# Attention scores from two 64-row halves of the array, with queries as two f16 parts and no shift rows

### Which function is being tuned?

```python
def attn(x, w_qkv, w_proj, q_gamma, q_beta, k_gamma, k_beta):
    B, S, C = x.shape                                    # 2, 2048, 256
    qkv = (x @ w_qkv).reshape(B, S, 3, 16, 16).transpose(2, 0, 3, 1, 4)
    q, k, v = qkv[0], qkv[1], qkv[2]
    q = layernorm(q, q_gamma, q_beta)                    # over the 16 of a head
    k = layernorm(k, k_gamma, k_beta)
    logits = einsum('bhsd,bhtd->bhst', q, k) / sqrt(16)
    out = einsum('bhst,bhtd->bhsd', softmax(logits), v)
    return out.transpose(0, 2, 1, 3).reshape(B, S, C) @ w_proj

x = x + layernorm(attn(layernorm(x), ...))
x = x + layernorm(moe(layernorm(x), ...))                # top 2 of 8 experts, and a shared one
```

### What was edited?

Queries become two f16 parts, both sides scaled by 2^8, and the scale is undone in the exponential. A score is then four products of parts, 64 rows; the inputs of a head lie twice in the 128 rows, with the first 512 queries of each 1024 in the lower 64 rows and the other 512 in the upper 64, and the two score matmuls of a step use one half each. The shift rows, their store, and the third part of the queries are gone. The bound is worked out in setup, and loaded by all engines ahead of the projection. Where it is large, a path of its own (`general_projection`, `true_maxima`, `general_attention`: the functions of before under new names) does its own projection and attention, and then the ordinary ones run too, with their result put aside; with these inputs it is jumped over.

```diff
-SAFE = 11.0
+SAFE = 60.0
+SCALE = 2.0 ** 8
+LOGIT = 1.0 / (SCALE * SCALE * DH ** 0.5)
...
 # setup, vector: the bound from the gains and biases, in place of their scaling
+            gbf = sb["gbf"]
+            gq, bq, gk, bk = (gb[:, i, :] for i in range(4))
+            for i, (u, w) in enumerate(((gq, gk), (gq, bk), (bq, gk), (bq, bk))):
+                v.tensor_tensor(gs[:, i, :], u, w, ALU.mult)
+            link(v.tensor_scalar(gbf[:], gb[:], SCALE, None, ALU.mult))
...
+            link(v.scalar_tensor_tensor(sb["guard"][:], a[:, 8:9], 0.5, a[:, 9:10], ALU.mult, ALU.max))
+            link(v.tensor_scalar(sb["ordinary"][:], sb["guard"][:], SAFE, None, ALU.is_le))
...
 # project_qkv
-        QP = [sbuf(f"QP{i}", [P, 3, KD, GT1], BF16) for i in range(2)]
+        QP = [sbuf(f"QP{i}", [P, 2, KD, GT1], F16) for i in range(2)]
...
-                for m in range(KD):
-                    ins = nc.scalar.activation(KP[s][:, 0, m], Y[1][:, m], ACT.Identity, bias=bcol[:, 1:2],
-                                               accum_out=ksum[:, m, bass.ds(g, 1)])
-                ins.then_inc(k_hi, 1)
+                nc.scalar.activation(KP[s][:, 0], Y[1][:], ACT.Identity, bias=bcol[:, 1:2]).then_inc(k_hi, 1)
...
-                v.scalar_tensor_tensor(rest[:], Y[0][:], bcol[:, 0:1], QP[s][:, 0], ALU.add,
-                                       ALU.subtract).then_inc(rest_done, 1)
+                v.scalar_tensor_tensor(QP[s][:, 1], Y[0][:], bcol[:, 0:1], QP[s][:, 0], ALU.add,
+                                       ALU.subtract).then_inc(q_lo, 1)
...
-            def q_middle(r, s):
-                g = r * STEPS + s
-                v.wait_ge(rest_done, g + 1)
-                v.tensor_copy(QP[s][:, 1], rest[:]).then_inc(q_mid, 1)
-
-            def q_low(r, s):
-                g = r * STEPS + s
-                v.wait_ge(q_mid, g + 1)
-                v.tensor_tensor(QP[s][:, 2], rest[:], QP[s][:, 1], ALU.subtract).then_inc(q_lo, 1)
...
-            link(v.memset(shift[:], 0.0))
-            v.tensor_scalar(shift[:, 0, :], shift[:, 0, :], fin[0:B * H, 12:13], None,
-                            ALU.add).then_inc(shift_ready, 1)
...
-            sp.wait_ge(shift_ready, 1)
-            sp.dma_start(dr["SH"].rearrange("i b n -> b i n"), shift[:]).then_inc(shift_stored, 16)
-            sp.wait_ge(shift_stored, 16)
...
+SIDE = 4 * DH
+HALF_LOADS = 16
+
+def load_halves(sp, dr, bh, Q, K, loaded):
+    b, h = bh // H, bh % H
+    qv = dr["QT"].rearrange("(i h d) (b c j n) -> h b i j d c n", h=H, d=DH, b=B, c=HALVES, j=2)
+    kv = dr["KT"].rearrange("(i h d) (b n) -> h b i d n", h=H, d=DH, n=S)
+    for j in range(2):
+        for u in range(4):
+            rows = slice(j * SIDE + u * DH, j * SIDE + (u + 1) * DH)
+            sp.dma_start(Q[rows, :].rearrange("p (c n) -> p c n", c=HALVES), qv[h, b, u % 2, j]).then_inc(loaded, 16)
+            sp.dma_start(K[rows, :], kv[h, b, u // 2]).then_inc(loaded, 16)
...
 # attention
-        Q = [sbuf(f"Q{i}", [CROWS, S], BF16) for i in range(2)]
-        K = [sbuf(f"K{i}", [CROWS, S], F16) for i in range(2)]
+        Q = [sbuf(f"Q{i}", [P, HALVES * QC], F16) for i in range(2)]
+        K = [sbuf(f"K{i}", [P, S], F16) for i in range(2)]
...
-                load_head(sp, dr, bh, Q[s], K[s], loaded[s])
-                sp.dma_start(Q[s][PAIR:CROWS, :], dr["SH"][:, bh, :]).then_inc(loaded[s], 16)
+                load_halves(sp, dr, bh, Q[s], K[s], loaded[s])
...
                 for j in range(2):
-                    ins = pe.matmul(sc[SC[s]][:, j * QC:(j + 1) * QC], K[head][:, k * P:(k + 1) * P],
-                                    Q[head][:, (2 * c + j) * QC:(2 * c + j + 1) * QC], start=True, stop=True)
+                    rows = slice(j * SIDE, (j + 1) * SIDE)
+                    ins = pe.matmul(sc[SC[s]][:, j * QC:(j + 1) * QC], K[head][rows, k * P:(k + 1) * P],
+                                    Q[head][rows, c * QC:(c + 1) * QC], start=True, stop=True)
...
-                nc.scalar.activation(pr[s % NP][:], sc[SC[s]][:], ACT.Exp).then_inc(exp_done, 1)
+                nc.scalar.activation(pr[s % NP][:], sc[SC[s]][:], ACT.Exp,
+                                     scale=LOGIT).then_inc(exp_done, 1)
...
-            for i in range(2):
-                v.memset(K[i][PAIR:CROWS, :], 1.0).then_inc(ones, 1)
+            ordinary = v.value_load(sb["ordinary"][0:1, 0:1], min_val=0, max_val=1)
...
+                kept = sb["O"][:, bass.ds((g + 1) * HALVES * ordinary, HALVES)]
+                ins = v.tensor_copy(kept.rearrange("p c j q d -> p q (c j) d"),
+                                    turned[s // GS].rearrange("p q (i d) -> p q i d", d=VZ)[:, :, :, 0:VU])
...
 # build
             setup(nc, dr, sb)
+            safe = int(np.float32(SAFE).view(np.int32))
+            bound = nc.values_load(sb["guard"][0:1, 0:1].bitcast(I32))
+            with nc.If(bound > safe):
+                sems = {name: nc.alloc_semaphore("g_" + name) for name in GENERAL_SEMS + MAXIMA_SEMS}
+                general_projection(nc, dr, sb, sems)
+                true_maxima(nc, dr, sb, [sems[name] for name in MAXIMA_SEMS])
+                general_attention(nc, dr, sb, sems)
+                nc.clear_and_free_semaphores(list(sems.values()))
+                all_cleared(nc)
             project_qkv(nc, dr, sb)
-        safe = int(np.float32(SAFE).view(np.int32))
-        bound = nc.values_load(sb["guard"][0:1, 0:1].bitcast(I32))
...
-            with nc.If(bound > safe):
-                true_maxima(nc, dr, sb, sems)
...
         attention(nc, dr, sb)
```

More of the change, by code:

```diff
@@ L408, in high, with _, norm_x, variances @@
                 act.wait_ge(mult_done, 2 * g + 2)
+                nc.scalar.activation(KP[s][:, 0], Y[1][:], ACT.Identity, bias=bcol[:, 1:2]).then_inc(k_hi, 1)
+            act.wait_ge(ones_set, 4)
+            pipelined(act, ROUNDS, STEPS, [(3, roots), (1, take_x), (4, high), (2, take_qk), (2, take_v)], peel=3)
+        @block.vector
+        def _(v):
+            for i in range(2):
+                v.tensor_copy(brow[:, i].rearrange("p (h d) -> p h d", d=DH),
+                              sb["gbf"][:, 2 * i + 1, :].unsqueeze(1).to_broadcast([P, P // DH, DH])
+                              ).then_inc(biases, 1)
+            for i in range(2):
+                v.memset(V32[i][:], 0.0).then_inc(ones_set, 1)
+            v.wait_ge(ones_set, 2)
+            for i in range(2):
+                v.memset(V32[i][:, :, :, DH:VU], 1.0).then_inc(ones_set, 1)
+            v.wait_ge(bias_turned, 1)
+            v.tensor_copy(bcol[:], RS[0][:, :, 0]).then_inc(biases, 1)
+            nl = Link(v, newton, 4)
+            def norm_x(r, s):
+                g = r * STEPS + s
+                wait(v, xT_psum, g - 1)
+                for t in range(G1):
+                    tile = bass.ds(g * G1 + t, 1)
+                    ins = v.tensor_scalar(xn[:, s, t, :], sb["x"][:, g * G1 + t, :], sb["mv"][:, tile, 0],
+                                          sb["rs"][:, tile], ALU.subtract, ALU.mult)
+                ins.then_inc(xn_ready, 1)
+            def variances(r, s):
+                g = r * STEPS + s
+                v.wait_ge(var_psum, g + 1)
+                wait(v, hr_ready, g)
+                v.tensor_scalar(hv[:], VAR[:], EPS, None, ALU.add).then_inc(hv_done, 1)
+            def deviations(r, s):
+                g = r * STEPS + s
+                nl.start(g)
+                v.wait_ge(hv_done, g + 1)
+                v.wait_ge(root_done, g + 1)
+                nl(v.reciprocal(hy[:], root[:, s]))
+                nl(v.tensor_tensor(ht[:], hy[:], hy[:], ALU.mult))
+                nl(v.tensor_tensor(ht[:], ht[:], hv[:], ALU.mult))
+                nl(v.tensor_scalar(ht[:], ht[:], -0.5, 1.5, ALU.mult, ALU.add))
+                wait(v, rs_psum, 2 * (g - 1))
+                v.tensor_tensor(hr[:, s], hy[:], ht[:], ALU.mult).then_inc(hr_ready, 1)
+                v.wait_ge(hr_ready, g + 1)
+            def multiply(r, s):
+                g = r * STEPS + s
+                for h, used in ((0, q_lo), (1, k_lo)):
+                    v.wait_ge(rs_psum, 2 * g + h + 1)
+                    wait(v, used, g)
+                    v.tensor_tensor(Y[h][:], C[s][h][:], RS[h][:], ALU.mult).then_inc(mult_done, 1)
+            def low(r, s):
+                g = r * STEPS + s
+                v.wait_ge(q_hi, g + 1)
+                v.scalar_tensor_tensor(QP[s][:, 1], Y[0][:], bcol[:, 0:1], QP[s][:, 0], ALU.add,
+                                       ALU.subtract).then_inc(q_lo, 1)
+                v.wait_ge(k_hi, g + 1)
+                v.scalar_tensor_tensor(KP[s][:, 1], Y[1][:], bcol[:, 1:2], KP[s][:, 0], ALU.add,
+                                       ALU.subtract).then_inc(k_lo, 1)
+            pipelined(v, ROUNDS, STEPS, [(3, variances), (0, norm_x), (4, multiply), (3, deviations),
+                                         (4, low)], peel=3)
@@ new lines, in _, with store_v32, store_qk @@
+        @block.gpsimd
```

(312 more changed lines are left out.)

101 lines of the change are left out of this document (43 added, 58 removed).

### What did one profiled run look like?

How to read it: one execution, slowest core, us unless ns; L and a number is a source line. 1 busy time by engine, 2 the same in 40 slices (tenths; PEclk the granted TensorE clock), 3 DMA queues, 4 the chain that set the end, 5 groups by cost and what they waited for, 6 DMA issues and landing times. The chain is left out here.

```text
span 1997.9 us, 31665 instructions
## 1 busy us (share of the span) xinstructions
PE 1857.2 (93%) x9784; PEld 808.7 (40%) x9785; DVE 500.8 (25%) x1394; ACT 1301.9 (65%) x1638; POOL 195.5 (10%) x333
## 2 busy tenths in 40 slices
PE   3993999999999999999999998569999999999994
PEld 2882222222222222222222224455666666666652
DVE  6996000000000000000000002755511121111188
ACT  1662999999999999999999995323322222222241
POOL 0000000000000000000000000211122222221273
PEclk9996999999999999999999998769999999999997
DMA  3443111111010111101010104113111111111253
GB/s 127 141 143 117 30 29 36 37 27 43 21 43 21 43 30 33 39 25 43 21 43 22 42 21 174 58 43 143 43 45 45 47 43 47 44 45 47 74 164 109
DMA packets 115207, 117.22 MB, mean 59 GB/s; under 512 B 45976, under 2 KB 96416, under 8 KB 115168
## 3 DMA queue, kind: packets, MB, share of 16 engines
q1 hardware_dynamic: 107344, 94.20, 15.1%
q0 software_dynamic: 7824, 22.55, 3.7%
HBM read 77.51 MB, written 39.19 MB: 58 GB/s over the span
## 5 line engine op out<-in xcount | busy, mean ns | idle before, releaser
L778 ACT ACTIVATE pr<-sc 128x1024 f32<-128x1024 f32 x1024 | 990.0, 1021 | 44.1 <-PE sc L739 31.2
L739 PE MATMUL sc<-Q,K 99*128 99x512 bf16 x2048 | 540.4, 383 | 28.9 <-DMA V<-VF 26.7
L755 PE MATMUL acc<-pr,V 128*32 128x512 f32 x4096 | 545.2, 605 | 0.0
L739 PEld LDWEIGHTS sc<-Q,K 99*128 99x128 f16 x2048 | 156.3, 98 | 577.5 <-ACT pr L778 441.3
L794 DVE COPY acc_sb<-acc 128x512 f32<-128x512 f32 x32 | 22.1, 691 | 924.0 <-PE acc L755 924.0
L1376 PE MATMUL Y<-W,hT 128*128 (+1 forms) x832 | 198.7, 382 | 1.6 <-DVE O L1475 1.1
L1352 PE MATMUL GP<-W,xsT 128*128 (+1 forms) x416 | 197.6, 598 | 0.0
L1356 PE MATMUL UP<-W,xsT 128*128 (+1 forms) x416 | 196.0, 593 | 0.0
L1428 ACT ACTIVATE hT<-HT 128x512 f32<-128x512 f32 x104 | 62.1, 597 | 164.0 <-PE HT L1365 164.0
L755 PEld LDWEIGHTS acc<-pr,V 128*32 128x32 f32 x4096 | 80.8, 108 | 217.4 <-ACT pr L778 163.1
L1376 PEld LDWEIGHTS Y<-W,hT 128*128 128x128 f32 x832 | 151.1, 192 | 19.3 <-issue 2.9
(11 more groups left out here) (209 smaller groups left out, 1111.1 us busy)
## 6 DMA issues: line engine op xcount, KB each, us to landing
Q<-QT SPq DMA_DIRECT2D x192, 64.0 KB
K<-KT SPq DMA_DIRECT2D x192, 64.0 KB
YS<-ys SPq DMA_DIRECT2D x88, 128.0 KB, 1.7
VF<-V SPq DMA_DIRECT2D x16, 512.0 KB, 3.2
V<-VF SPq DMA_DIRECT2D x32, 256.0 KB
W<-in_L_ffn_w SPq DMA_DIRECT2D x16, 512.0 KB, 10.4
QT<-QP SPq DMA_DIRECT2D x16, 384.0 KB, 2.6
x<-in_L_attn_x SPq DMA_DIRECT2D x4, 1024.0 KB, 10.8
```

Source lines behind the costliest of these rows:

```text
L739: ins = pe.matmul(sc[SC[s]][:, j * QC:(j + 1) * QC], K[head][:, k * P:(k + 1) * P], Q[head][:, (2 * c + j) * QC:(2 * c + j + 1) * QC], sta ...
L755: ins = pe.matmul(acc[head][i * VZ:(i + 1) * VZ, :], V32[head][:, k, :], pr[(s - HALVES + 1 + c) % NP][:, j * QC:(j + 1) * QC], start=(k = ...
L778: nc.scalar.activation(pr[s % NP][:], sc[SC[s]][:], ACT.Exp).then_inc(exp_done, 1)
```

### How long did it take before?

| | before |
|---|---|
| median of 3 runs | 2000.52 us (1999.88 to 2001.93) |
| profiled execution, its own time | 1999.8 us |
| its span in the trace | 1997.9 us |
| busy: PE, PEld (weight loads) | 1857.2 us (93%), 808.7 us |
| busy: ACT, DVE, POOL | 1301.9 us (65%), 500.8 us (25%), 195.5 us |
| mean granted clock of TensorE | 0.969 |

### Did it help?

Run time went down by 4.8%.

| | before | after |
|---|---|---|
| median | 2001.19 us (1999.88 to 2001.93) | 1904.13 us (1902.7 to 1905.12) |
| span of the profiled execution | 1997.9 us | 1903.3 us |
| ratio after to before | | 0.9515, 95% interval 0.9499 to 0.9532 |

What follows compares the result with a forecast made beforehand. The prediction took ScalarE to bound attention and TensorE to be always busy in the projection. Its terms, 16 + 2 + 2 + 9 - 1.5 = 27.5 us less, gave 1973 us, range 1960 to 1989.

Steps and rivals of the forecast that it cites:

- ScalarE sets the pace; a steady step gains nothing: Attention's steady state: ScalarE sets about 0.97 us a step, so halving the score matmuls' array time buys nothing.
- The waits of up to 0.5 us at the head changes: Attention, about the head changes: ScalarE's waits for TensorE, 20.9 us in 46, can be removed; 16 us taken.
- Score matmuls on two row halves run side by side: Attention: a step's two score matmuls on two row halves should need about half the array time.
- The projection gives 4 us, 2 in its middle and 2 at its end: Projection: VectorE loses two passes a token group; 2 us in the middle, 2 us in the last two groups' drain.
- The shift rows' chain gives 9 us, and the branch behind it 2: Between projection and attention: head loads start some 9 us earlier without bound and shifts; moving guard load and branch saves 2.
- The larger number of loads: Before attention's first score: 17 loads for a head in place of 14 cost 1.5 us more.
- Moving the guard's load costs as much as it saves, 2 us: Guard's load and branch move ahead of the projection: about 2 us cost there against 2 us saved before attention.
- The rival, a clock that falls with less work for TensorE: Attention: TensorE's clock falls to 1.2 GHz for part, value matmuls hold ScalarE up, about 2040 us; chance of slower 0.06.

### Why was the prediction wrong?

The main cause of the gain: attention was bound by TensorE, not by ScalarE. A round is two steps. In each round TensorE did four score matmuls one after another (0.97 us to the start of the values) and eight value passes (1.00 us), 1.97 us in all, against 1.84 us for two exponentials at ScalarE's own pace. Side by side in two row halves, the four score matmuls take 0.54 us instead of 0.97, the round needs 1.54 us, and ScalarE limits. That took 81.7 of the 94.6 us. Four runs show it. With exponentials an eighth shorter the kernel before stayed at 1998 us (2001 without), and the changed kernel fell from 1904 to 1809 us. With most of its value matmuls cut to half their columns, and scores as they were, the kernel before fell to 1923 us. With both score matmuls put into one half, the changed kernel went back to 1.01 us a step wherever the clock was full.

- **"ScalarE sets the pace; a steady step gains nothing" failed**, and it is the step that cost the forecast: 16 us were given to attention, all of it to the head changes, and 81.7 came. The steady rounds, put at nothing, gave most of it: 512 rounds 0.13 us shorter come to an estimated 67 us. The step rested on ScalarE's exponentials running back to back apart from the listed waits. They did not: in the kernel before they started by turns 0.92 and 1.04 us apart, so with records of 1.02 us every second one began 0.02 to 0.03 us after the one ahead had ended, a pause too short for the list. Nor was the pace 0.97 us a step; that is busy time divided by exponentials (337.68 us for 350), and a round of two took 1.97. The tell was in the rows that were read: from 250 to 600 us TensorE was idle 0.8 us and ScalarE 12.3 us. Another lies in the length of the records. In the kernel after, where ScalarE is the limit, its records overlap and are 1331 ns long on average at 0.918 us apart; in the kernel before they were 1021 ns.
- **The waits of up to 0.5 us at the head changes would go: right.** All but two of the 46 went. They were 20.9 us, the lesser part of the stage; what the steady rounds do not account for, about 15 us, is near the 16 forecast.
- **Score matmuls on two row halves run side by side: right.** The scores' part of a round fell by 0.43 us, that of two 512-column matmuls. The Trainium skill, page "TensorEngine Tiling (Array Packing)", section Tiling Modes, says that different tiles can load weights and multiply in parallel; the trace agrees, with 0.54 us for 0.97.
- **The projection gives 4 us, 2 in its middle and 2 at its end: it gave 0.15.** From its first query and key matmul to the last query store it took 140.02 us before and 139.87 after. The middle gave nothing: from the second group's first query and key matmul to the last group's it took 113.14 and 113.13 us. VectorE lost its two passes a group (43.3 us busy in 50 instead of 48.6), but TensorE was busy in all 50.0 us, with 272 matmuls both times. The end, from there to the last query store, fell from 19.13 to 17.41 us, nearly as forecast. The first group gave that back: it took 9.33 us instead of 7.75. Of its first 16 matmuls more started at the slow spacing, 0.43 us apart, before the spacing fell to 0.22 (13 against 6).
- **The shift rows' chain gives 9 us, and the branch behind it 2: nearly.** From the last query store to the first head load 12.75 us became 3.29, 9.5 less for both. The larger number of loads cost 1.0 us to the first score, against a forecast of 1.5.
- **Moving the guard's load costs as much as it saves, 2 us: wrong.** The first query and key matmul came at 39.27 us instead of 33.82, 5.5 us later: VectorE's first operation of the projection was 4.2 us later behind the load and the branch, and a table load of 1.28 us on ScalarE, which the kernel before did not have there, lies on the path. So only 3.6 us were won up to the first exponential, where the terms of the forecast give 11.5.
- **8 us that the prediction did not see.** Between the last exponential and the experts 129.6 us became 121.3. With the all-reduce of the bound gone from the projection, GpSimd's first addition after attention starts 0.2 us after its input instead of 10.1 us. With one all-reduce put back, off every path, the delay was 8.0 us and the kernel 7.7 us slower, so the all-reduce causes most of it; why the delay was 2 us longer before stays open. What GpSimd does in that time no row shows. The Trainium skill, page "GPSIMD Engine Reference", section Instruction dispatch, tells of about 6 us of code loading at the first call of a freshly loaded library function, with no instruction in the profile. Whether this delay is of that kind was not tested.
- **The rival, a clock that falls with less work for TensorE, did not come.** The clock was granted at 1.00 from 250 to 1100 us, with TensorE busy 93% of that time.

So the direction was right, but most of the gain came from a term put at nothing: what the forecast counted came to about 15 us at the head changes and 3.6 ahead of attention, against 27.5 in all.

The Trainium skill, page "ScalarE: Activation LUTs", section What ACT_TABLE_LOAD costs, says that an activation takes 0.833 ns a column and that activations back to back overlap by about 93 ns. The runs agree: 1021 ns for 1024 columns and 914 ns for 896 give 0.836 ns a column, and in the kernel after, exponentials 918 ns apart are 103 ns closer than a record of 1021 ns is long. In the kernel before only the two exponentials of one round overlapped so, 0.92 us apart; the next round's first came 1.04 us later, with no overlap.

### What carries over to other kernels?

When two engines both look busy all the time, compare their idle times in a steady window, and the starts of single records with their length. The list of waits can leave out a pause that comes back every round. An engine whose records lie end to end at the length of a single one may be starting on demand; here the limiting engine was the one whose records overlapped and grew longer. Sum what each engine does one after another in a round, and price a change by the difference between the two sums, not by the waits that the profile names. A cheap test is to shorten one engine's work by an eighth: where it buys nothing, the limit is elsewhere.

### What did the runs show of the hardware?

With both score matmuls in the lower 64 rows TensorE was busy without a gap from the first score at 193.4 us, and its clock was still granted at 0.50 (1.2 GHz) up to 381 us; then it rose to 1.00 (2.4 GHz) while the work stayed the same. Value matmuls over all rows ran between the scores. In the kernel before, with 99 rows, and in the one after, with two halves side by side, it was granted at 1.00 and 0.98 from 200 to 250 us. The four executions with one half had mean granted clocks of 0.930 to 0.957, and their times spread over 55 us. What decides on it was not tried.

An all-reduce on GpSimd made an ordinary addition more than a thousand microseconds later start 8.0 us late in the kernel that differs in this alone. In three kernels with the all-reduce of before the addition started 9.4 to 10.1 us after its input, and in three without any 0.2 us. No GpSimd instruction in the traces fills that time.
